# Unread products on TensorE and another order of the first loads in a graph attention kernel

**Trace summary.** One profiled execution on the slowest core, in us unless ns is written; L12 is line 12 of the kernel. 1 busy time (PEld: TensorE's weight loads), 2 busy tenths in 40 slices (PEclk: granted clock), 3 DMA queues, 4 the chain that ended last, 5 costly groups with the idle time before them and its releaser, 6 DMA issues.

```text
span 537.9 us, 15193 instructions
## 1 busy us (share of the span) xinstructions
PE 505.4 (94%) x6717; PEld 457.5 (85%) x6717; DVE 474.4 (88%) x714; ACT 451.0 (84%) x458; POOL 31.7 (6%) x64
## 2 busy tenths in 40 slices
PE   6999997679999999999999999999999999999993
PEld 5777785679999999999999999999999999744542
DVE  4465678998999989999999999999999899888886
ACT  2678698889998999999999999999998869356664
POOL 2000000000000000000000000000000000024542
PEclk9999998899999999999999999999999999999997
DMA  7999991220202202020120102202022040014443
GB/s 268 364 335 361 324 284 20 89 74 8 80 2 81 79 2 81 2 80 21 62 80 2 80 2 80 80 1 80 2 81 80 1 138 4 1 60 139 134 136 119
DMA packets 30433, 52.75 MB, mean 98 GB/s; under 512 B 18336, under 2 KB 19616, under 8 KB 26400
## 3 DMA queue, kind: packets, MB, share of 16 engines
q1 hardware_dynamic: 29824, 51.26, 28.8%
q10 hardware_dynamic: 544, 0.52, 0.3%
HBM read 43.25 MB, written 4.33 MB: 88 GB/s over the span
## 4 chain that ended last, share of the span: by engine, by line
PE 66%; ACT 16%; DVE 10%; DMA 5%; issue 2%; SPq 1%; POOLq 0%; POOL 0%; DVEq 0%; ACTq 0%
PE sums L414 31%; PE bank L430 17%; ACT tring L537 11%; PE sums L481 10%; PE sums L341 5%; DMA Vp<-tring 4%; DVE tring L829 3%; ACT low L579 1%; DVE tring L705 1%; DVE Vp L770 1%; PE bank L469 1%; ACT Vp L558 1%; DVE xp L764 1%; DMA abc<-in_x_dram 1%; ACT tring L507 1%
## 5 line engine op out<-in xcount | busy, mean ns | idle before, releaser
L537 ACT ACTIVATE tring<-abc,ab 128x2048 int8<-128x2048 f32 (+1 forms) x160 | 310.0, 2015 | 0.0
L414 PE MATMUL sums<-Vp,tring 128*128 128x132 f16 x4096 | 245.8, 222 | 13.4 <-DVE tring L829 8.1
L414 PEld LDWEIGHTS sums<-Vp,tring 128*128 128x128 fp8e4 x4096 | 239.8, 98 | 16.8 <-DVE tring L829 8.7
L829 DVE TENSOR_TENSOR tring<-adj,tring 128x512 uint32<-128x512 uint32 x256 | 166.8, 684 | 10.2 <-ACT tring L537 10.0
L430 PE MATMUL bank<-Vp,adj 128*128 128x132 f16 x2048 | 126.1, 221 | 0.7 <-DVE Vp L770 0.7
L705 DVE TENSOR_SCALAR tring<-abc,ab 128x2048 int8<-128x2048 f32 (+1 forms) x98 | 124.3, 1268 | 0.0
L430 PEld LDWEIGHTS bank<-Vp,adj 128*128 128x128 fp8e4 x2048 | 122.1, 96 | 1.3 <-DVE Vp L770 1.1
L341 PE MATMUL sums<-Vp,abc 128*128 128x272 f32 x256 | 63.6, 402 | 3.5 <-DVE acc L688 2.8
L341 PEld LDWEIGHTS sums<-Vp,abc 128*128 128x128 f32 x256 | 48.4, 195 | 13.5 <-ACT abc L496 3.7
L481 PE MATMUL sums<-abc,Vp 128*128 128x512 f32 (+1 forms) x136 | 57.5, 568 | 0.3 <-ACT Vp L624 0.3
L481 PEld LDWEIGHTS sums<-abc,Vp 128*128 128x128 f32 x136 | 24.7, 190 | 22.9 <-issue 22.0
(11 more groups left out here) (90 smaller groups left out, 287.7 us busy)
## 6 DMA issues: line engine op xcount, KB each, us to landing
Vp<-in_adj_dram SPq DMA_DIRECT2D x16, 1024.0 KB, 7.8
abc<-a_rows SPq DMA_DIRECT2D x15, 1024.0 KB, 4.7
abc<-in_x_dram SPq DMA_DIRECT2D x16, 256.0 KB, 5.5
Vp<-in_x_dram SPq DMA_DIRECT2D x16, 256.0 KB, 3.0
out_dram<-Vp SPq DMA_DIRECT2D x16, 256.0 KB, 2.1
abc<-in_L_gnn_W_out_dram SPq DMA_DIRECT2D x1, 1024.0 KB, 5.3
Vp<-in_L_gnn_W_seq_dram ACTq DMA_DIRECT2D x2, 256.0 KB, 3.3
Vp<-in_L_gnn_W_seq_dram SPq DMA_DIRECT2D x2, 256.0 KB, 4.7
```

The lines of the kernel that those rows point to most:

```text
L414: mm = pe.matmul(bank[b][:, c * 2 * VW:(c + 1) * 2 * VW], slot(jt)[:, it * P:(it + 1) * P].bitcast(F8), Vp[:, h, jt, :, :], start=(jt == 0 ...
L537: return act.activation(slot(jt)[:, columns], row(h)[:, columns], ACT.Sign, bias=ab[:, jt, H + h:H + h + 1], scale=-1.0)
L829: dve.tensor_tensor(words, adj8[:, jt, :].bitcast(U32), words, ALU.bitwise_and).then_inc(t_ready, 1)
```

**Starting point.**

| what | value |
|---|---|
| median of three runs | 540.7 us (540.33 to 540.82) |
| the profiled execution's own time | 539.98 us |
| span of its profile | 537.9 us |
| TensorE busy | 505.4 us (94%) |
| VectorE busy | 474.4 us (88%) |
| ScalarE busy | 451.0 us (84%) |
| GpSimd busy | 31.7 us (6%) |

**Computes.**

```python
seq = (x @ W_seq).reshape(N, H, DH)
score1 = jnp.einsum('nhd,d->hn', seq, a1)
score2 = jnp.einsum('nhd,d->hn', seq, a2)
scores = score1[:, :, None] + score2[:, None, :]
scores = jax.nn.leaky_relu(scores, negative_slope=ALPHA)
scores = scores + (1.0 - adj)[None, :, :] * MASK_VAL
attn = jax.nn.softmax(scores, axis=-1)
hidden = jnp.einsum('hij,jhd->ihd', attn, seq).reshape(N, D_IN)
hidden = hidden @ W_out + b_out
out = layernorm(x + jax.nn.elu(hidden))
```

**Modification.** TensorE gets products of a matrix of ones that nobody reads (`warm`), in seven places: 14 before the first loaded data, 5 behind the first small products, 4 before and 4 behind `w_times_a`, 5 before and 5 behind the transposition of `mx`, and 24 before the first mask product. The wait for the identity matrix goes from the start to just before the first `turn_x`. The load of `a2` goes from the sync queue to ScalarE's, W's parts 0 and 2 go to the sync queue, and parts 1 and 3 to ScalarE's. VectorE and GpSimd now make the extra columns of parts 0 and 2, TensorE those of parts 1 and 3; ScalarE instead of VectorE copies TensorE's to their place, and tile 0's products take the parts in the order 0, 1, 3, 2 (all later tiles too).

```diff
-BY_PE = (2, 3)
+BY_PE, BY_VECTOR = (1, 3), (0, 2)
 XS, STAGE, TURNED = 6, 4, 4
...
         idf = misc[:, 372:372 + P]
+        ones16 = ones.bitcast(F16)
         E = tring[:, NT - 1, :].bitcast(F32).rearrange("p (t s h) -> p t s h", t=NT, s=2)
...
         a_spread, block_set, block_ready = sem("a_spread"), sem("block_set"), sem("block_ready")
-        w_turned, w_copied, wa_made = sem("w_turned"), sem("w_copied"), sem("wa_made")
+        w_turned, w_copied, wa_made, wa_copied = sem("w_turned"), sem("w_copied"), sem("wa_made"), sem("wa_copied")
         x_loaded = [sem(f"x_loaded{r}") for r in range(XS)]
...
+        def load_a(eng, r, a):
+            eng.dma_start(a_row[:, r, :].rearrange("p (q d) -> p q d", d=DH),
+                          a.rearrange("(o q d) -> o q d", o=1, q=1).to_broadcast([1, P // DH, DH])).then_inc(a12_loaded, 16)
         def load_w(eng, k):
...
-            for r, a in enumerate((a1, a2)):
-                sp.dma_start(a_row[:, r, :].rearrange("p (q d) -> p q d", d=DH),
-                             a.rearrange("(o q d) -> o q d", o=1, q=1).to_broadcast([1, P // DH, DH])).then_inc(a12_loaded, 16)
+            load_a(sp, 0, a1)
             load_x(0)
-            for k in range(1, KT, 2):
+            for k in range(0, KT, 2):
                 load_w(sp, k)
...
         def _(pe):
-            pe.wait_ge(ident, 1)
+            def warm(n):
+                for _ in range(n):
+                    pe.matmul(bank[2][:, 0:2 * P], ones16[:, 0:P], ones16, start=True, stop=True)
...
-            def project(t, parts=range(KT)):
+            def project(t, parts=(BY_VECTOR[0],) + BY_PE + (BY_VECTOR[1],)):
                 r = t % 2
...
                 for k in parts:
-                    if t == 0:
-                        pe.wait_ge(wa_ready, 2 * min(k + 1, BY_PE[0]) + sum(j <= k for j in BY_PE))
+                    if t == 0 and k in BY_PE:
+                        pe.wait_ge(wa_copied, BY_PE.index(k) + 1)
+                    elif t == 0:
+                        pe.wait_ge(wa_ready, 2 * (BY_VECTOR.index(k) + 1))
                     for s in range(2):
                         mm = pe.matmul(bank[2 + 2 * r + s][:, 0:WC], xT[:, r, k * P:(k + 1) * P], Wx[:, k, s, :],
-                                       start=(k == 0), stop=(k == KT - 1))
+                                       start=(k == BY_VECTOR[0]), stop=(k == BY_VECTOR[1]))
                 return mm
...
             pe.wait_ge(ones_set, 1)
+            warm(14)
             pe.wait_ge(a12_loaded, 32)
...
             mm.then_inc(a_spread, 1)
+            warm(5)
+            pe.wait_ge(ident, 1)
             turn_x(0)
...
             turn_w(1)
+            warm(4)
             pe.wait_ge(block_ready, 1)
...
             w_times_a(1)
-            project(0, range(0, 2))
+            warm(4)
+            project(0, BY_VECTOR[:1])
             turn_x(1)
-            project(0, range(2, KT)).then_inc(seq_made, 1)
+            project(0, BY_PE + BY_VECTOR[1:]).then_inc(seq_made, 1)
             for t in range(1, NT - 2):
...
+            pe.wait_ge(seq_copied, NT - 1)
+            warm(5)
             pe.wait_ge(mx_ready, 1)
             pe.transpose(bank[6][0:2 * H, 0:P], mx, idf).then_inc(mx_turned, 1)
+            warm(5)
             pe.wait_ge(mcol_ready, 1)
...
             mm.then_inc(a_turned, 1)
+            warm(24)
             pe.wait_ge(row0_copied, 4)
...
         def _(act):
-            for k in range(0, KT, 2):
+            load_a(act, 1, a2)
+            for k in range(1, KT, 2):
                 load_w(act, k)
...
+            def copy_wa(n):
+                act.wait_ge(wa_made, n + 1)
+                act.copy(Wx[:, BY_PE[n], :, half:WC], wa_bank(n)).then_inc(wa_copied, 1)
             copy_x(0)
...
             copy_w(1)
+            copy_wa(0)
+            copy_wa(1)
             copy_x(1)
...
             dve.wait_ge(a12_copied, 2)
-            for k in range(BY_PE[0]):
+            for n, k in enumerate(BY_VECTOR):
                 dve.wait_ge(w_loaded[k], 16)
...
                 for r in range(2):
-                    dve.wait_ge(wa_prod[r], k + 1)
+                    dve.wait_ge(wa_prod[r], n + 1)
                     dve.tensor_reduce(Wx[:, k, r, half:WC], wtmp[r][:, k], AX.X, ALU.add).then_inc(wa_ready, 1)
-            for n, k in enumerate(BY_PE):
-                dve.wait_ge(wa_made, n + 1)
-                dve.tensor_copy(Wx[:, k, :, half:WC], wa_bank(n)).then_inc(wa_ready, 1)
...
             pool.wait_ge(a12_copied, 2)
-            for k in range(BY_PE[0]):
+            for k in BY_VECTOR:
                 pool.wait_ge(w_loaded[k], 16)
```

**Predicted.** The prediction took DMA transposes on full DMA engines to bound the first stage from 35 us on, and VectorE's masks the seam. Its terms, 1 us (thin stretch) and 0.5 us (earlier loads), sum to 1.5 us: 539.2 us, range 537.2 to 540.8.

**Outcome.** Change in run time: -0.26%.

The kernel after takes 538.89 us in the median of 20 runs (537.86 to 540.67), the kernel before 540.75 us. The ratio of their runs is 0.9974 with a 95% interval from 0.9964 to 0.9984: faster by 0.16 to 0.36% (the quotient of the two medians is 0.9966). One run of before took 1047.46 us; it counts as slow and isn't in the ratio. The others of before lie between 538.49 and 541.55 us, a spread wider than the gain: one profiled execution set beside another shows where time goes, and not how large the gain is. The profiled execution of after took 538.88 us.

A forecast was written before the change was run, and what follows sets the result against it.

The forecast's parts named there:

- The front: Start of first stage, on TensorE: full pace and a shorter queue bring the first cast of `adj` some 4 us earlier.
- The half pace: TensorE until 16.4 us: about half its pace; ending it saves 1.9 us on tile 0's half, about 1.6 on W with a1, a2.
- the full pace: TensorE at the start: unread products bring it from the first data on, if the 1.9 and 1.6 us savings hold.
- a shorter queue: Ahead of the first x at the start: the shorter queue saves about 0.6 us.
- The DMA engines as full: First stage: share 1.00 at 21 to 23 us, at only 227 GB/s; earlier casts only queue transposes and loads earlier.
- the thin stretch: Around 21 us in the first stage, DMA moving only 227 GB/s: an estimated 1 us can be won.
- Loads issued earlier: First stage: loads issued earlier win about 0.5 us.
- 2.5 of 4 us taken up by DMA: First stage: first cast some 4 us earlier, but full DMA engines let only 1.5 us be won.
- The seam between the stages: Start of second stage: unread products hold TensorE's clock, 0.57 before, but VectorE's masks set the pace: no gain.
- The strongest way to a slower kernel: At the seam: 24 unread products take 4.7 us, 2.2 us beyond the idle time, and the kernel ends at 542.9 us.

**Why the prediction was right in size and wrong in its route.**

**The main cause.** The kernel fell from 540.75 to 538.89 us because the unread products ahead of the first data and between the first products bring TensorE to its full clock sooner, at 3.98 to 10.31 us in five profiled executions with them and at 15.18 to 16.19 us in three without. With them alone put into the kernel before it took 538.92 us (ratio 0.9975, interval 0.9954 to 0.9997); with the new order of loads and split of W alone 540.18 us (1.0004, 0.9986 to 1.0022); with them alone taken out of after 540.25 us (0.9990, 0.9974 to 1.0006). The Trainium skill, "TensorE: Matmul & The Clock Gate", section "What's actually happening", says that the engine's clock is held back by default and that activity releases it; the trace agrees, as four products of one shape take 2.16 us without and 1.08 us with the unread ones.

**The front, predicted to bring the first cast of `adj` 4 us sooner.** Nearly right in its sum, and less so in its terms. The half pace cost what was forecast: 1.87 us on tile 0 (1.9 was forecast) and 1.57 us on the products of W with a1 and a2 (from 3.42 to 1.85 us; 1.6 was forecast). But the full pace did not come with the first data. In after the clock rose at 9.96 us, and turning the first tile of x still took 1.06 us, where 0.60 us is the full pace. The 0.6 us for a shorter queue didn't reach the cast either: the products of W with a1 and a2 began at 10.00 us instead of 9.28, with four unread products on the chain right ahead of them for 0.78 us. With the new order and split alone they began at 8.54 us. In return the new split leaves four products of tile 0 instead of eight ahead of the second turn of x, which no term of the prediction has; that run's first cast came 2 us sooner at half pace. The first cast of after came 3.2 us sooner.

**The DMA engines as full, so that little passes.** This step failed. The prediction took a DMA share of 1.00 at 21 to 23 us as a sign that nothing more fits, and allowed 1 us for the thin stretch there, a size that no row gave. That stretch is as thin after (190 GB/s against 227), so it is not where the gain came from. At the first turned tile of `adj` that VectorE copies to its place (tile 0) the lead, by which an event comes sooner in after, was indeed down to 0.38 us. By the copy of tile 2 it was 2.55 us and by that of tile 4 3.43 us (40.48 against 43.91 us). A share near 1 doesn't tell whether bytes move: from 28.4 to 30.0 us the engines of before had a share of 1.33 and moved 44 GB/s. Stalls of this kind lie between the copies of tiles 0 and 2 in the three profiled executions without the products at the start, which need 10.2 to 11.8 us from one copy to the other at 272 to 305 GB/s. In the five with them none lies there, and they need 8.1 to 8.7 us at 363 to 386 GB/s. That the sooner clock is what moves the stall is argued from these eight executions and not shown by a run.

**Loads issued earlier, predicted 0.5 us.** Not shown. With the new order and split alone the first load of `adj` is issued at 5.25 us instead of 5.83, and the ratio is 1.0004. Its interval (0.9986 to 1.0022) holds a gain of 0.5 us as well as none. The Trainium skill, "Trainium Kernel Development and Optimization", section "Key Constraints", says that DMAs issued from several engines run on the same 16 DMA engines and that only issue time is saved; the ratio of 1.0004 fits that.

**Where the rest went.** The prediction had 2.5 of 4 us taken up by DMA. The runs show two takers. In after a stall lay from 48.4 to 50.0 us, and the lead fell to 0.97 us at the copy of tile 6. Then TensorE, now ahead of VectorE, waited 2.05 us and ran the next tile in 5.59 us, at a granted clock of 0.66 from 54 to 59 us. With the unread products at the seam between the two stages taken out, an execution that was the same up to there ran that tile in 3.90 us and reached the first mask product 1.15 us sooner. With 18 more unread products in the middle of the stage the median was 538.19 us (ratio 0.9949, 0.9937 to 0.9962; six executions). The Trainium skill, "TensorE: Matmul & The Clock Gate", section "HAM oscillation — how this bites in real kernels", describes an engine that waits for data and goes on at the low clock; the trace agrees in that execution, though the same wait of 2.05 us cost nothing in the other.

**The seam between the stages, predicted no gain.** Right: without the unread products there the kernel took 538.95 us, and the fourth tile of masks starts 6.14 us behind the first either way.

**The strongest way to a slower kernel**, 24 unread products at the seam that outlast their wait. It didn't come: they took 2.78 us at a clock of 1.00 and left 0.28 us of idle time before the first mask product.

So the 539.2 us forecast lies close to 538.89 by luck: of the two terms of its sum, the thin stretch is not where the gain came from, and the earlier loads are not shown to bring any.

**Open.** Why the DMA engines stall with work outstanding was not tried, nor which of the four groups of unread products at the start are needed. Nor is it settled by which step TensorE's pace at the start gets the lead into the transposes between 24 and 35 us. Holding the first cast back by 3.07 us kept the gain (539.28 us, 0.9975), so the first cast is not that step. In before ScalarE waits 2.00 us for a turned tile of x until 28.03 us, and in after the cast at 27.21 us waits for its load instead; that this is the step is only argued.

**What to carry to other kernels.**

A lead at the start of a stage is worth what of it arrives at the stage's last event; follow it along the chain event by event, since a DMA stall or a lost clock can take it halfway. Unread products ahead of the first data can bring TensorE's full clock forward, but they stand in its queue like any others: read from the durations when the pace rises. When an engine is made earlier it waits more, and TensorE can lose its clock in that wait: ask where the lead turns into idle time, and fill it there. A DMA share near 1 is no proof that data moves; read it with the GB/s beside it, in slices of less than half a us.

**What the runs showed of the hardware.**

- The granted clock reads 1.00 in the rows of before from 11 to 15 us, while products of one shape take twice as long (eight in 3.87 us, then 2.00) as after 16.5 us. Twice is the step between TensorE's two levels, 1.2 and 2.4 GHz. The trace has no record of the clock ahead of its rise (16.19 us in before, 9.96 us in after), and the column counts time without a record as 1.00. At the start of an execution the durations tell the pace, not that column.
- With the same 14 unread products ahead of the first data the clock rose at 3.98, 4.84, 8.88, 9.96 and 10.31 us in five executions.
- In all eight profiled executions the DMA engines stalled in the first stage while transposes and loads were outstanding: a share of 1.33 at 44 GB/s from 28.4 to 30.0 us in before, 1.31 at 44 GB/s from 48.4 to 50.0 us in after, 0.77 at 21 GB/s from 44.8 to 46.0 us with more unread products in mid stage.
- One idle time of 2.05 us ahead of the same tile cost TensorE its clock in one execution (5.59 us for the tile) and not in another (3.90 us); one of 2.10 us, with the first cast held back, cost it too (5.59 us).
